# One graph-attention and ternary layer on one core: v in blocks of four, three and one tiles, and no offset products ahead of the last square

## What was changed

v is handled in three blocks of 4, 3 and 1 tiles: one wait, one signal and one VectorE copy for a block in place of one for each tile. The transposes of block 0 stand after chunk 44, its weighting after chunk 45; block 1 is transposed after chunk 47. All of `prime` now stands behind the last square. `sum_weights(j)` are reductions of a `wo` chunk's weights on VectorE.

```diff
-V_TURN_AFTER = {42: (0, 1), 44: (2, 3), 46: (4, 5), 47: (6,)}
-VALUES_AFTER = {44: (0, 1), 46: (2, 3), 47: (4, 5)}
+V_BLOCKS = (slice(0, 4), slice(4, 7), slice(7, 8))
+V_TURN_AFTER = {44: 0, 47: 1}
+VALUES_AFTER = {45: 0}
...
-PRIMED = 4
...
-            def v_turn(u):
-                pe.wait_ge(evacuated, 5 * T + u + 1)
-                if u >= 2:
-                    pe.wait_ge(v2_ready, u - 1)
-                nc.tensor.transpose(turn_ps[0:N, u % 2, 0:P], v2_t[:, u, :], ident).then_inc(v2_turned, 1)
...
+            def v_turn(b):
+                tiles = V_BLOCKS[b]
+                pe.wait_ge(evacuated, 5 * T + tiles.stop)
+                if b >= 2:
+                    pe.wait_ge(v2_ready, b - 1)
+                for i, u in enumerate(range(tiles.start, tiles.stop)):
+                    mm = nc.tensor.transpose(turn_ps[0:N, b % 2, i * P:(i + 1) * P], v2_t[:, u, :], ident)
+                mm.then_inc(v2_turned, 1)
+
+            def weighted_values(b):
+                tiles = V_BLOCKS[b]
+                pe.wait_ge(v2_ready, b + 1)
+                pe.wait_ge(s_att_t, 2 if b == 0 else 4)
+                if b >= 2:
+                    pe.wait_ge(out_t_ready, b - 1)
+                for i, u in enumerate(range(tiles.start, tiles.stop)):
+                    for par in range(2):
...
+                        mm = nc.tensor.matmul(mid[D * par:D * par + D, 2 * (b % 2), i * N:(i + 1) * N],
+                                              v2[:, h * D:(h + 1) * D], att_t[:, a, :], start=True, stop=True)
                 mm.then_inc(values_done, 1)
...
             weights_landed(WO)
             pe.wait_ge(evacuated, WO - 1)
-            pe.wait_ge(out_t_ready, 4)
+            pe.wait_ge(out_t_ready, 1)
             for k in range(4):
                 product(WO, k, out_t)
-            v_turn(7)
-            weighted_values(6)
+            v_turn(2)
+            weighted_values(1)
             weights_landed(WO + 1)
             pe.wait_ge(evacuated, WO)
             for k in range(4):
                 product(WO + 1, k, out_t)
-            weighted_values(7)
-            pe.wait_ge(out_t_ready, 6)
+            weighted_values(2)
+            pe.wait_ge(out_t_ready, 2)
             for g in (WO, WO + 1):
-                for k in (4, 5):
+                for k in (4, 5, 6):
                     product(g, k, out_t)
-            pe.wait_ge(out_t_ready, 7)
-            for g in (WO, WO + 1):
-                product(g, 6, out_t)
-            pe.wait_ge(out_t_ready, 8)
+            pe.wait_ge(out_t_ready, 3)
...
-            prime(0, PRIMED)
             pe.wait_ge(squares, 8)
             square_product(sq[:, 7, :], False, True).then_inc(s_var_ps, 1)
-            prime(PRIMED, T * len(OFFSET_TILES))
+            prime()
...
+            def values_copy(b):
+                tiles = V_BLOCKS[b]
+                dve.wait_ge(v2_turned, b + 1)
+                nc.vector.tensor_copy(v2[:, tiles.start * P:tiles.stop * P],
+                                      turn_ps[0:N, b % 2, 0:(tiles.stop - tiles.start) * P]).then_inc(v2_ready, 1)
+
+            def out_copy(b):
...
+                dve.wait_ge(values_done, b + 1)
+                nc.vector.tensor_copy(out_t[:, tiles, :].rearrange("p t n -> p (t n)"),
+                                      mid[:, 2 * (b % 2), 0:count * N]).then_inc(out_t_ready, 1)
...
-            for u in range(2):
-                values_copy(u)
             sum_weights(1)
-            for u in range(2, 4):
-                values_copy(u)
-            for u in range(2):
-                out_copy(u)
+            values_copy(0)
             sum_weights(3)
-            for u in range(4, 6):
-                values_copy(u)
-            for u in range(2, 4):
-                out_copy(u)
+            out_copy(0)
             for i in range(2):
                 sum_tree(i)
             sum_weights(5)
-            values_copy(6)
-            for u in range(4, 6):
-                out_copy(u)
-            values_copy(7)
-            for u in range(6, 8):
-                out_copy(u)
+            values_copy(1)
+            values_copy(2)
+            out_copy(1)
+            out_copy(2)
             sum_tree(2)
             sum_weights(7)
```

More of the change, by code:

```diff
@@ L526, in att_turn @@
                 mm.then_inc(s_att_turned, 1)
-            def v_turn(u):
-                pe.wait_ge(evacuated, 5 * T + u + 1)
-                if u >= 2:
-                    pe.wait_ge(v2_ready, u - 1)
-                nc.tensor.transpose(turn_ps[0:N, u % 2, 0:P], v2_t[:, u, :], ident).then_inc(v2_turned, 1)
[L534 to L543, removed]
+            def v_turn(b):
[14 more added lines that the diff above has]
+                    for par in range(2):
+                        h = 2 * u + par
+                        a = (2 * par + u // HG) * HG + u % HG
+                        mm = nc.tensor.matmul(mid[D * par:D * par + D, 2 * (b % 2), i * N:(i + 1) * N],
+                                              v2[:, h * D:(h + 1) * D], att_t[:, a, :], start=True, stop=True)
                 mm.then_inc(values_done, 1)
@@ L558, in _ @@
                         att_turn(n)
[L559 to L562, removed]
+                if g in V_TURN_AFTER:
+                    v_turn(V_TURN_AFTER[g])
+                if g in VALUES_AFTER:
+                    weighted_values(VALUES_AFTER[g])
             weights_landed(WO)
             pe.wait_ge(evacuated, WO - 1)
-            pe.wait_ge(out_t_ready, 4)
+            pe.wait_ge(out_t_ready, 1)
             for k in range(4):
                 product(WO, k, out_t)
-            v_turn(7)
-            weighted_values(6)
+            v_turn(2)
+            weighted_values(1)
             weights_landed(WO + 1)
@@ L607, in sums_to, with prime @@
                 return mid[:, o // 2, o % 2 * N:(o % 2 + 1) * N]
-            def prime(first, last):
-                for i in range(first, last):
+            def prime():
+                for i in range(T * len(OFFSET_TILES)):
                     o, k = i // len(OFFSET_TILES), OFFSET_TILES[i % len(OFFSET_TILES)]
@@ L783, in inverse @@
                 nc.vector.reciprocal(rsm[:, heads], ssm[:, heads]).then_inc(s_inv, 1)
[L785 to L791, removed]
+            def values_copy(b):
[4 more added lines that the diff above has]
+            def out_copy(b):
+                tiles = V_BLOCKS[b]
+                count = tiles.stop - tiles.start
+                dve.wait_ge(values_done, b + 1)
+                nc.vector.tensor_copy(out_t[:, tiles, :].rearrange("p t n -> p (t n)"),
+                                      mid[:, 2 * (b % 2), 0:count * N]).then_inc(out_t_ready, 1)
             def sum_weights(j):
@@ L833, in _ @@
             total_weights()
-            dve.wait_ge(out_t_ready, T)
+            dve.wait_ge(out_t_ready, len(V_BLOCKS))
             nc.vector.tensor_tensor(weighted[:], out_t[:], w_total[:].unsqueeze(2).to_broadcast([P, T, N]),
```

## The computation

```python
h = layernorm(x)
q2 = ((h @ wq.T + bq) @ wiq.T + biq).reshape(96, 16, 64).transpose(1, 0, 2)
k2 = ...                                   # the same with wk, wik
v2 = ...                                   # the same with wv, wiv
scores = einsum('hnd,hmd->hnm', q2, k2) / 8 + mask[None]      # mask from 3,072 edges
out = einsum('hnm,hmd->hnd', softmax(scores), v2)
x = x + out.transpose(1, 0, 2).reshape(96, 1024) @ wo.T + bo
y = layernorm(x)
x_dq = clip(round(y / scale), -127, 127) * scale
return x + x_dq @ (ternary_weight - 1).T + bias
```

## Baseline

| | before |
|---|---|
| median of 3 runs | 108.93 us (106.62 to 109.29) |
| profiled execution, its own time | 107.42 us |
| its span in the profile | 105.3 us |
| granted TensorE clock, mean | 0.996 of full speed |
| TensorE busy with matmuls (PE) | 97.6 us, 93% |
| VectorE busy (DVE) | 54.9 us, 52% |
| ScalarE (ACT), GpSimd (POOL) | 39.3 us, 34.9 us |
| v copies, L787, 8 of them | 2.0 us in all |
| chain that ended last | TensorE 84% of the span |

### Profiler output for the unedited kernel

How to read it: one execution, slowest core, us unless ns; L and a number is a source line. 1 busy time by engine, 2 the same in 40 slices (tenths; PEclk the granted TensorE clock), 3 DMA queues, 4 the chain that set the end, 5 groups by cost and what they waited for, 6 DMA issues and landing times.

```text
span 105.3 us, 4754 instructions
## 1 busy us (share of the span) xinstructions
PE 97.6 (93%) x2094; PEld 90.0 (85%) x2094; DVE 54.9 (52%) x153; ACT 39.3 (37%) x118; POOL 34.9 (33%) x53
## 2 busy tenths in 40 slices
PE   6999999969999999997978999999999999999870
PEld 3469999869999999996977999899988899998860
DVE  0373650898355494585000993000654869586961
ACT  1340851612621623521221447757132554052510
POOL 4006055031400960000000003323999940999200
PEclk9999999999999999999999999999999999999998
DMA  2999999998999999999999999999999999700004
GB/s 87 378 355 392 420 405 417 392 370 266 316 356 386 346 361 349 369 375 370 416 398 412 388 405 395 417 402 416 403 405 406 409 411 402 297 0 6 0 0 149
DMA packets 10244, 34.87 MB, mean 331 GB/s; under 512 B 1393, under 2 KB 2033, under 8 KB 10225
## 3 DMA queue, kind: packets, MB, share of 16 engines
q1 hardware_dynamic: 9792, 34.31, 84.4%
q10 hardware_dynamic: 432, 0.27, 0.9%
HBM read 34.18 MB, written 0.39 MB: 328 GB/s over the span
## 4 chain that ended last, share of the span: by engine, by line
PE 84%; DMA 6%; issue 3%; DVE 2%; SPq 1%; ACT 1%; DVEq 1%
PE proj_ps L469 62%; PE mid L469 9%; DMA slots<-in_w_proj 6%; PE mid L640 2%; PE mid L542 2%; PE mid L516 2%; PE mid L507 2%; PE mid L525 2%; PE turn_ps L532 1%; PE turn_ps L469 1%; PE turn_ps L603 1%; DVE stat L874 1%; DVE res L907 1%; DVEq L99 0%; PE mid L598 0%
## 5 line engine op out<-in xcount | busy, mean ns | idle before, releaser
L469 PE MATMUL proj_ps<-act_t,slots 128*64 128x96 f32 x768 | 33.7, 247 | 1.7 <-issue 1.7
L469 PEld LDWEIGHTS proj_ps<-act_t,slots 128*64 128x64 f32 x768 | 32.3, 137 | 2.4 <-issue 2.2
L469 PE MATMUL proj_ps<-xn_t,slots 128*64 128x96 f32 x512 | 23.2, 247 | 1.1 <-issue 1.0
L469 PEld LDWEIGHTS proj_ps<-xn_t,slots 128*64 128x64 f32 x512 | 21.6, 137 | 1.9 <-issue 1.6
L324 POOL TENSOR_TENSOR att<-att,rsm 96x384 f32<-96x384 f32 x4 | 3.3, 826 | 31.1 <-DVE rsm L783 31.1
L708 DVE COPY_PREDICATED winner<-att 96x384 f32<-96x384 uint32 x12 | 9.8, 818 | 6.2 <-ACT att L379 5.4
L371 ACT ACTIVATE qk<-proj_ps,small_sb 128x96 f32<-128x96 f32 x16 | 5.5, 341 | 16.3 <-PE proj_ps L469 16.3
L305 POOL TENSOR_TENSOR src_hot<-src_is,vote_w 128x576 bf16<-128x576 bf16 x4 | 4.9, 1215 | 18.3 <-DVE src_is L698 18.3
L371 ACT ACTIVATE act_t<-proj_ps,small_sb 128x96 f32<-128x96 f32 x16 | 5.5, 341 | 14.3 <-PE proj_ps L469 14.3
L341 POOL TENSOR_SCALAR w_bf<-slots 128x1024 bf16<-128x1024 int32 x6 | 6.1, 1047 | 4.0 <-DVE weighted L840 4.0
L772 DVE SCALAR_TENSOR_TENSOR att<-mid,mask 96x384 f32<-96x384 f32 x4 | 2.2, 548 | 9.1 <-PE mid L516 9.0
(11 more groups left out here) (132 smaller groups left out, 130.4 us busy)
## 6 DMA issues: line engine op xcount, KB each, us to landing
slots<-in_w_proj SPq DMA_DIRECT2D x56, 512.0 KB, 6.3
slots<-in_w_ternary SPq DMA_DIRECT2D x8, 512.0 KB, 6.3
out<-res SPq DMA_DIRECT2D x2, 192.0 KB, 1.9
x_t<-in_x_turned ACTq DMA_DIRECT2D x1, 192.0 KB, 3.0
x_t<-in_x_turned SPq DMA_DIRECT2D x1, 192.0 KB, 2.8
const_sb<-in_const SPq DMA_DIRECT2D x1, 160.5 KB, 7.0
edges_sb<-in_edges ACTq DMA_DIRECT2D x1, 36.0 KB, 6.4
small_sb<-in_small ACTq DMA_DIRECT2D x1, 34.5 KB, 4.3
```

The lines of the kernel that those rows point to most:

```text
L469: mm = nc.tensor.matmul(bank[c:c + D, :], slots[:, g % SLOTS, k * P + c:k * P + c + D], operand[:, k, :], start=(k == 0), stop=(k == T - 1))
```

## Timing with the edit

Faster: a run takes 1.0% less time than it did.

The time does not change by anything near 2%, and whether the kernel became a little faster the times alone do not settle. The medians of all 20 runs a side are 107.38 us after (104.78 to 109.32) and 107.34 us before (106.07 to 109.29), the means 107.2 and 107.5; that difference of 0.3 us has an interval from 1.0 us less to 0.4 us more. The ratio of 0.990 (95% interval 0.985 to 0.994) is taken over each kernel's undisturbed runs alone, those within 1.5% of its own fastest, 6 after and 11 before, so that it hangs in good part on the one run of 104.78 us.

A forecast was written before the change was run, and what follows sets the result against it. TensorE was taken to bound the kernel where v is handled. Gains of 0.35 us (blocks of v) and 0.2 (tail) sum to about 0.55, less than the runs' spread: no change, 107.7 us, range 106.2 to 109.0, within 2% 0.90.

The forecast's parts named there:

- The bound: Where v is handled: TensorE bounds the kernel with no idle time, VectorE waits for it (5.7 us), and longer copies gain nothing themselves.
- The blocks of v: Transposes and weightings of v: blocks of 4, 3 and 1 take 3.03 us for 3.61, 0.58 less at most, counted 0.35.
- The last square: Tail: four offset products (0.28 us) moved from ahead of the last square start the variance 0.25 us earlier, counted 0.2.
- the limit from GpSimd's bound for the rounding: Tail: the bound, ready at 97.99 us, allows about 0.25 us of gain before it becomes the next limit; counted 0.2.
- The new waits: Block 1's VectorE copy, 384 columns for 128, takes 0.55 us, covered by half a chunk and a turn, about 0.9; no stall.
- The way to slower: Gap ahead of the last square drops the clock to 1.2 GHz, ternary matmuls (5 us) take twice as long: 112.5 us; slower 0.03.

## Looking back

### Why the prediction was right, and which term was mis-sized

The forecast was no change within 2%, 107.7 us, from a gain of 0.55 us; measured were 107.38 us after and 107.34 before, medians of 20 runs each. The main cause of the measured outcome: the change takes 0.52 us from two stretches of TensorE's work, half a per cent, and single runs of either kernel scatter by 3 to 5 us. 0.29 us of it is one short group of transposes less, and 0.23 us is four offset products (matmuls of the ternary product with a constant operand) that no longer stand ahead of the last square. The ratio over the faster runs, 0.990 (0.985 to 0.994), would be 0.6 to 1.6 us less; the means of all runs differ by 0.3 us, with an interval that holds both 0.52 and nothing. That 0.52 lies so near the forecast of 0.55 is helped by two terms that were off in opposite ways, 0.35 for 0.29 and 0.2 for 0.23. The 0.52 is a gain of the two stretches, read from one trace of each kernel, and is not shown in the whole time.

**The bound.** Forecast: TensorE bounds the part where v is handled, and longer VectorE copies gain nothing by themselves. The runs agree: with the copies cut up by tile again and only TensorE's blocks kept, this part took 12.53 us against 12.46 with the block copies and 12.75 before.

**The blocks of v.** Forecast: 0.58 us by its sum, cut to 0.35 for reasons that were not worked out in numbers. Measured: 0.29 us. The direction was right, but this is the term that was mis-sized: the sum is twice what was measured, and that the cut came so near was in part luck. The sum had two groups of transposes less, and two groups of weightings less at a first-tile surcharge of 0.16 us each. In fact only one surcharge into and one out of a group went. The first pair of transposes already rode on the attention's turns, where it took 0.22 us for two with nothing to get in (the next pair took 0.35), so four groups that paid became three. And the rows in which one tile's weighting took 0.32 us and two took 0.48 each held 0.15 us that belonged to the transpose ahead of them: a weighting (one tile's product with the attention) costs 0.165 us a tile in a group of any size, and the surcharge is that of a change of layout (how many columns of the array the stationary side takes) after the 96-wide transposes, which fell on whatever came next, a weighting or a product. What counts is the number of groups of transposes, at 0.28 us each. Spreading four transposes so that two groups more arose cost 0.58 us; making each transpose two plain matmuls 64 columns wide, like the products, took the surcharge away in full (0.87 us for four, 0.22 each from the first on, and 1.32 for the chunk behind, which is 1.47 behind a 96-wide group). Dropping the transpose mode at 96 wide did not: 0.17 us in and 0.15 out were still there. With the transposes split into 64 and 32 columns, weight loads stood idle 0.17 to 0.20 us at each change between the two widths. The Trainium skill, page TensorEngine Tiling (Array Packing), section Key Properties, says that a change of the tiling mode drains TensorE, while a move to another tile does not. The traces agree, with 0.13 to 0.17 us into the other width and 0.15 out of it, and nothing between two 64-wide parts.

**The last square.** Forecast: without four offset products (0.28 us) ahead of it the last square sum starts 0.25 us earlier, counted as 0.2. Measured: 0.23 us (1.32 to 1.09 from first square sum to square root); the rest is now a wait for ScalarE's square, which was ready 0.05 us before its weights began to load. Putting the four products back alone gave 1.32 us again, putting sixteen there 1.81, with the stage behind unchanged at 2.26 us. The step that failed here is the limit from GpSimd's bound for the rounding, taken to be fixed at its old time: the work on it itself waits for the square root, so it moved along, and the bound still came 0.21 us ahead of its reader.

**The new waits.** Forecast: VectorE's copy of three tiles takes 0.55 us and is covered by half a chunk and a turn. It took 0.55 us (82.58 to 83.13), and its weighting, at 83.60 in the chain, follows the turn ahead of it without a wait.

**The way to slower.** The granted clock might have fallen in the gap that opens ahead of the last square. The gap was small (weight loads idle for 0.18 us, the matmuls for some 0.05), and the clock did not fall: in the kernel after it is 1.00, the level of 2.4 GHz, both from the first square sum to the square root and from there to the first quantised product. These are the two windows (window, its length, then busy us and instructions of PE, PEld, DVE, ACT and POOL, the clock, the share of the DMA engines, GB/s):

```profile
95.05:96.14 1.09, 1.09 (x23) 0.80 (x20) 0.91 (x5) 0.28 (x1) 1.09 (x3) 1.00 0.00 0
96.14:98.40 2.26, 2.10 (x48) 1.96 (x47) 1.85 (x8) 0.77 (x3) 1.02 (x3) 1.00 0.04 7
```

### What to carry to other kernels

On a TensorE that never idles, look at what a short group costs its neighbours: compare the same product's length behind different predecessors, as 1.32 and 1.47 us here, before putting a surcharge on the group in which it appears. Count changes of array width, not instructions: gather the odd-width matmuls, put them next to others of the same width, or bring them to the neighbours' width. Filler work is free only where the engine waits anyway; ahead of the chain's last input each matmul that outlasts the wait costs its time (here 0.23 of 0.28 us for four, 0.51 us for twelve more). And before believing a ratio over selected runs, compare the means and medians of all of them.

### What the runs showed of the hardware

- A change of the stationary side's width costs time in itself; a change of operand at the same width does not (weightings between products: 0.17 us for one tile, 0.66 for four). Going from 64-wide to 96-wide matmuls cost 0.13 us (0.17 for plain ones) and back 0.15; for turns split into 64 and 32 columns, which change twice in each tile, four took 2.64 us where four in two 64-wide parts took 0.87.
- Plain passes of 128 columns (a plain f32 matmul stands in the trace as two) followed each other every 0.055 us at 64 wide, where each tile takes two matmuls, and every 0.11 us at 96 wide; a transpose at 96 wide stands as one pass of 0.11 us. So the padded 64-wide turns cost twice as much each as transposes (0.22 us against 0.11) and won it all back at the edges: 12.47 us against 12.46 for the part in which v is handled.
- TensorE's gaps that end on nothing in the profile ("issue") go with a part of the scatter: those of 0.1 us and more on the chain summed to 2.6 us in the changed kernel's profile (span 104.7 us) and to 5.3 us in that of the kernel with only the offset products moved (108.5 us). They are not all of it: with the turns as two 64-wide matmuls they summed to 2.7 us in a span of 106.3. Their number and lengths differed from run to run. What they are stays open.
